# A gated product transposed by VectorE and a round trip through memory instead of by TensorE

## The chip, the cores and the metric

The kernel runs on one core of one Trainium2 chip. The metric is the device time of one execution in microseconds. Three runs of the kernel before gave 984.71, 983.18 and 981.78 us; the median is 983.18 us.

## What is computed

The input x has 128 x 32 rows of 512 numbers. The 128 samples of 32 rows each pass through a gated feed-forward layer with an adapter (a low-rank correction of rank 16, chosen per sample), are added back, and then pass through a mix of their 32 rows, with one of 16 matrices chosen per sample. Cut to what matters:

```
gate = x @ W_gate.T + 0.5 * B_gate[s] (A_gate[s] x)      # 512 -> 1376
up   = x @ W_up.T   + 0.5 * B_up[s]   (A_up[s] x)
act  = silu(gate) * up
down = act @ W_down.T + 0.5 * B_down[s] (A_down[s] act)  # 1376 -> 512
x = x + down
x = x + W[condition].T x          # per sample, over its 32 rows
```

All numbers are float32.

## The kernel before

**Tiles.** The 4096 rows are cut into 32 tiles of 128 rows (4 samples). All weights stay in SBUF. For precision each operand of a matmul is kept as two parts, hi (rounded to TensorE's fp32r by a ScalarE copy) and lo (the rest, by a VectorE subtraction), and each product takes three matmuls: hi with hi, hi with lo, lo with hi.

**One tile on TensorE.** `dense(i, j, g)` makes a third j of the gate (g = 0) or up (g = 1) values: 12 matmuls of 480 columns, into one of three PSUM banks. Its first columns hold the adapter's inner values; VectorE masks them (`t_mask`), TensorE transposes them (`t_transpose`), and `adapt(i, j, g)` adds the adapter with two matmuls. ScalarE makes `silu(i, j)` of the gate into act_sb and VectorE multiplies it with up in place (`mul(i, j)`, line 594). The product lies with rows on partitions and has to be turned before it can be the stationary side of the down matmuls. It has 11 chunks of 128 columns (the last has 96), handled in three batches of 3, 4 and 4: `act_transpose(i, b)` (line 790) is one TensorE transpose a chunk into the bank tr_ps, ScalarE's `act_t` copies that to at_hi, VectorE's `act_t` subtracts to at_lo, and `down(i, b)` (line 815) runs six matmuls a chunk into the two banks d_banks. After batch 2 the down adapter follows: `td_mask`, `td_transpose`, `td_t`, `adapt_down` (lines 834 and 836). VectorE's `h_sum` (line 639) adds x to d_banks, ScalarE and VectorE split the sum (`h_part`), `mix` multiplies it with the sample's matrix in three matmuls, and `out_sum` (line 648) makes the output rows.

**Order.** The order on each engine is written out by hand, in a function `step` for each engine; every engine works strictly in that order and waits on semaphores. Tiles overlap: a step i holds tile i's dense, adapt, down of batches 0 and 1, and tile i-1's batch 2, down adapter and mix. `down(i, 0)` writes d_banks from the start, so it waits for `at_done` of its batch, for `ad_done` (adapter weights) and for `h_done`, which h_sum of tile i-1 raises. The first tile's step also splits the weights; tiles 2 to 29 run in a loop of pairs, tiles 0, 1, 30 and 31 are written out.

**SP.** Every DMA is issued by SP, in one queue, in this order per tile: load_xt(i+2), four index reads and load_mix(i), four index reads, load_a(i+2) (adapters, 4 x 152 KB, waits for ad_done), load_x(i), load_b(i+2) (4 x 204 KB, waits for bd_done), store(i-1).

Of the kernel before, what the change touches and what calls it, by code (L numbers as in the profile page):

```python
# [38 lines left out]
P = 128  # L39
LORA_SCALE = 0.5  # L40
WARM_UP = 56


class Tile:
# [16 lines left out]
    def of_parity(self, k):  # L61

        return self.pair * k + k * (self.offset // 2 + 1)


def build(nc, x_rows, x_cols, w_gu, w_down, a_all, b_all, w_mix, indices, out):
# [7 lines left out]
    NS = 3  # L74
# [7 lines left out]
    BATCH = max(len(b) for b in batches)  # L82
# [8 lines left out]
    with ExitStack() as ctx:  # L91
# [31 lines left out]
        act_sb = sb("act_sb", [P, F])  # L123
# [10 lines left out]
        idx = sb("idx", [1, 2, indices.shape[2]], I32)  # L134
# [41 lines left out]
        mul_done = sem("mul_done")  # L176
        at_mm = sem("at_mm")
# [33 lines left out]
        slots = [stage[:, n, :] for n in range(4)]  # L211
        slots += [xr[:, n, :] for n in range(2)]
# [17 lines left out]
        def b_half(tile):  # L230

            return (slice(0, SR), slice(SR, P)) if tile.parity == 0 else (slice(SR, P), slice(0, SR))

# [25 lines left out]
        def _(sp):  # L259
# [7 lines left out]
            def adapters(tile):  # L267
                return [sp.value_load(idx[0:1, 0, bass.ds(tile.times(SAMPLES, s), 1)], min_val=0,
                                      max_val=a_all.shape[0] - 1) for s in range(SAMPLES)]
# [18 lines left out]
            def load_mix(tile, first=False):  # L288
                which = [sp.value_load(idx[0:1, 1, bass.ds(tile.times(SAMPLES, s), 1)], min_val=0,
# [59 lines left out]
            def step(i, more=True, head=False):  # L349
# [17 lines left out]
            step(Tile(0, TILES - 1), more=False)  # L367
# [16 lines left out]
        def _(act):  # L384
# [47 lines left out]
            def silu(tile, j, first=False):  # L432
                q = tile.times(NS, j)
                act.wait_ge(gate_mm, q + 1)
                if first:
                    act.wait_ge(w_done, ACT_PIECES)
                else:

                    act.wait_ge(at_mm, tile.times(NS, -1 if j == 0 else 0))
                nc.scalar.activation(act_sb[:, gu_cols(j)], gu_out(j, 0), ACT.Silu).then_inc(silu_done, 1)  # L440

            def act_t(tile, b, first=False):
                s = (tile.parity * NS + b) % 2
                act.wait_ge(at_mm, tile.times(NS, b + 1))
# [27 lines left out]
            def first_step(i):  # L472
# [20 lines left out]
                act_t(i, 0, first=True)  # L493
# [7 lines left out]
                act_t(i, 1, first=True)  # L501
# [8 lines left out]
            def step(i, nxt=True, second=False):  # L510
# [4 lines left out]
                act_t(i - 1, 2)  # L515
                t_t(i)
                if nxt:
                    a_gu(i + 1)
                silu(i, 0)
                silu(i, 1)  # L520
                if nxt:
                    b_slice(i + 1, 0)
                act_t(i, 0)
                a_down(i)
                if nxt:
                    b_slice(i + 1, 1)
                td_t(i - 1, first=second)
                silu(i, 2)
# [18 lines left out]
            act_t(last, 2)  # L547
# [4 lines left out]
        def _(dve):  # L552
# [42 lines left out]

            def act_t(tile, b):
                s = (tile.parity * NS + b) % 2
# [10 lines left out]
            def t_mask(tile, first=False):  # L608
# [4 lines left out]
                for g in range(2):  # L613
                    for d in range(2):
                        last = nc.vector.tensor_tensor(t_own[:, g, d, :], gu_ps[g][:, 0:SR], own[:], ALU.mult)
                last.then_inc(t_done, 1)

            def td_mask(tile, first=False):
# [3 lines left out]
                for d in range(2):  # L622
                    last = nc.vector.tensor_tensor(td_own[:, d, :], td_ps, own[:], ALU.mult)
                last.then_inc(td_done, 1)
# [26 lines left out]
            def first_step(i):  # L651
# [18 lines left out]
                act_t(i, 0)  # L670
# [6 lines left out]
                act_t(i, 1)  # L677
# [9 lines left out]
            def step(i, nxt=True, second=False):  # L687
# [3 lines left out]
                act_t(i - 1, 2)  # L691
                t_mask(i)
                t_t(i)
                if nxt:
                    a_gu(i + 1)
                td_mask(i - 1, first=second)
# [4 lines left out]
                act_t(i, 0)  # L701
# [12 lines left out]

            nc.vector.memset(own[:], 0.0).then_inc(own_zero, 1)
# [12 lines left out]
            step(Tile(0, TILES - 1), nxt=False)  # L728
            last = Tile(0, TILES - 1)
            act_t(last, 2)  # L730
# [7 lines left out]
        def _(pe):  # L738
# [45 lines left out]
            def act_transpose(tile, b, head=False):  # L784
                pe.wait_ge(mul_done, tile.times(NS, b + 1))
                if not (head and b == 0):
# [72 lines left out]
            def step(i, prev=True, head=False, second=False, tail=False):  # L859
# [28 lines left out]
                if tail:  # L888
                    act_transpose(i, 2)
                down(i, 1, head=head)  # L890
# [14 lines left out]
            step(last, tail=True)  # L905
# [50 lines left out]
```

## Time and profile before

| What | Value |
|---|---|
| Median of the runs | 983.18 us (981.78 to 984.71) |
| The profiled execution, span from first to last instruction | 980.3 us |
| TensorE busy | 961.5 us, 98% |
| VectorE busy | 461.9 us, 47% |
| ScalarE busy | 340.0 us, 35% |
| Mean granted TensorE clock | 0.992 |
| DMA | 81.03 MB, 83 GB/s |

The profiled execution has no time of its own besides its span; what a run takes outside first and last instruction is the difference to the median. In the rows, PE is TensorE's matmuls, PEld its weight loads, DVE is VectorE, ACT is ScalarE, SPq is the queue of SP. Matmuls overlap, so the distance from one start to the next is what one costs, not its duration.

### The profile page before, as it was taken

The numbers are of one execution on the slowest core, as the hardware profiler recorded it, in microseconds if no ns is written. First come the engines' busy times: TensorE is split into PE (matmuls) and PEld (weight loads), VectorE is DVE, ScalarE is ACT, GpSimd is POOL, SyncE is SP. The second block draws the span as 40 slices with busy tenths as digits, with TensorE's granted clock in tenths as the row PEclk, the third lists the DMA queues.
The fourth block names the chain that finished last, engine by engine and source line by source line (L and its number), as shares of the span: only waits on it lengthen the run. The fifth ranks groups of instructions, "written<-read, shape, count | busy, mean of one in ns | idle before, by whom it ended". The sixth has DMA issues, their size and how long they took to land.

```text
span 980.3 us, 16647 instructions
## 1 busy us (share of the span) xinstructions
PE 961.5 (98%) x5527; PEld 868.8 (89%) x5527; DVE 461.9 (47%) x870; ACT 340.0 (35%) x611; POOL 0.9 (0%) x7
## 2 busy tenths in 40 slices
PE   6989999999999999999999999999999999999998
PEld 5779999899899899899899899899898999998897
DVE  4854445344445344455344454344454444454433
ACT  4643334333334232334232334233334233343221
POOL 0000000000000000000000000000000000000000
PEclk9899999999999999999999999999999999999999
DMA  8854432334432434432434422434422334423300
GB/s 234 242 113 86 93 74 69 79 56 92 92 70 66 85 56 92 92 69 59 91 57 92 92 62 67 81 67 92 91 62 68 74 74 92 85 61 75 58 23 21
DMA packets 47521, 81.03 MB, mean 83 GB/s; under 512 B 12337, under 2 KB 31794, under 8 KB 45458
## 3 DMA queue, kind: packets, MB, share of 16 engines
q1 hardware_dynamic: 47506, 80.84, 38.0%
q8 instruction: 8, 0.13, 0.1%
q14 instruction: 7, 0.06, 0.0%
HBM read 72.42 MB, written 8.39 MB: 82 GB/s over the span
## 4 chain that ended last, share of the span: by engine, by line
PE 94%; DMA 2%; DVE 2%; SPq 1%; issue 0%; ACT 0%; ACTq 0%
PE d_banks L815 28%; PE gu_ps L767 17%; PE gu_ps L765 16%; PE gu_ps L764 16%; PE gu_ps L779 4%; PE gu_ps L781 4%; PE tr_ps L790 4%; DMA stage<-in_w_down 1%; DMA b_raw<-in_b_all 1%; PE d_banks L834 1%; PE d_banks L836 1%; PE t_bank L744 1%; PE mix_ps L847 1%; PE mix_ps L846 1%; PE mix_ps L848 1%; DVE b_gu L554 1%
## 5 line engine op out<-in xcount | busy, mean ns | idle before, releaser
L764 PE MATMUL gu_ps<-wgu_hi,xt_hi 128*128 128x480 f32 x768 | 300.1, 391 | 2.2 <-issue 1.3
L767 PE MATMUL gu_ps<-wgu_hi,xt_lo 128*128 128x480 f32 x768 | 293.2, 382 | 0.0
L765 PE MATMUL gu_ps<-wgu_lo,xt_hi 128*128 128x480 f32 x768 | 292.2, 381 | 0.0
L386 ACT ACTIVATE at_hi<-tr_ps 128x384 fp32r<-128x384 f32 (+2 forms) x128 | 55.3, 459 | 323.1 <-PE tr_ps L790 323.1
L764 PEld LDWEIGHTS gu_ps<-wgu_hi,xt_hi 128*128 128x128 f32 x768 | 145.1, 189 | 24.9 <-DVE wgu_lo L554 2.0
L554 DVE TENSOR_TENSOR at_lo<-tr_ps,at_hi 128x384 fp32r<-128x384 f32 (+2 forms) x128 | 63.8, 519 | 216.0 <-ACT at_hi L386 212.1
L767 PEld LDWEIGHTS gu_ps<-wgu_hi,xt_lo 128*128 128x128 f32 x768 | 144.6, 188 | 22.5
L765 PEld LDWEIGHTS gu_ps<-wgu_lo,xt_hi 128*128 128x128 f32 x768 | 145.0, 189 | 20.2
L815 PE MATMUL d_banks<-wd_hi,at_hi 128*128 128x256 f32 (+2 forms) x704 | 156.8, 303 | 0.6 <-DVE wd_lo L554 0.6
L815 PE MATMUL d_banks<-wd_lo,at_hi 128*128 128x256 f32 (+2 forms) x704 | 150.9, 295 | 0.0
L815 PE MATMUL d_banks<-wd_hi,at_lo 128*128 128x256 f32 (+2 forms) x704 | 150.8, 295 | 0.0
L554 DVE TENSOR_TENSOR b_gu<-b_raw,b_gu 64x960 fp32r<-64x960 f32 (+1 forms) x96 | 106.3, 1109 | 44.1 <-ACT b_gu L386 40.6
L815 PEld LDWEIGHTS d_banks<-wd_hi,at_hi 128*128 128x128 f32 (+1 forms) x704 | 118.7, 190 | 3.5 <-DVE wd_lo L554 0.9
L440 ACT ACTIVATE act_sb<-gu_ps 128x480 f32<-128x480 f32 (+1 forms) x96 | 53.2, 554 | 194.2 <-PE gu_ps L781 194.2
L815 PEld LDWEIGHTS d_banks<-wd_lo,at_hi 128*128 128x128 f32 (+1 forms) x704 | 118.0, 189 | 0.0
L815 PEld LDWEIGHTS d_banks<-wd_hi,at_lo 128*128 128x128 f32 (+1 forms) x704 | 117.9, 189 | 0.0
L386 ACT ACTIVATE b_gu<-b_raw 64x960 fp32r<-64x960 f32 (+1 forms) x96 | 92.4, 964 | 5.2 <-DMA b_raw<-in_b_all 4.0
L779 PE MATMUL gu_ps<-b_gu,tt_hi 128*128 128x480 f32 (+1 forms) x192 | 72.1, 376 | 5.2 <-DVE tt_lo L554 4.6
L594 DVE TENSOR_TENSOR act_sb<-gu_ps,act_sb 128x480 f32<-128x480 f32 (+1 forms) x96 | 60.7, 633 | 24.6 <-PE gu_ps L781 23.1
L781 PE MATMUL gu_ps<-b_gu,tt_lo 128*128 128x480 f32 (+1 forms) x192 | 71.4, 372 | 0.0
L639 DVE TENSOR_TENSOR xr<-d_banks,xr 128x512 f32<-128x512 f32 x32 | 22.1, 692 | 68.7 <-PE d_banks L836 68.7
L790 PE MATMUL tr_ps<-ident,act_sb 128*128 128x128 f32 (+1 forms) x352 | 53.9, 272 | 0.0
(61 smaller groups left out, 660.6 us busy)
## 6 DMA issues: line engine op xcount, KB each, us to landing
b_raw<-in_b_all SPq DMA_DIRECT2D x128, 204.0 KB, 5.8
a_raw<-in_a_all SPq DMA_DIRECT2D x128, 152.0 KB, 2.3
xt_raw<-in_x_cols SPq DMA_DIRECT2D x32, 256.0 KB, 6.6
xr<-in_x_rows SPq DMA_DIRECT2D x32, 256.0 KB, 2.9
out<-xr SPq DMA_DIRECT2D x32, 256.0 KB, 6.8
stage<-in_w_down SPq DMA_DIRECT2D x8, 256.0 KB, 4.4
mix_raw<-in_w_mix SPq DMA_DIRECT2D x128, 4.0 KB, 2.4
stage<-in_w_gu SPq DMA_DIRECT2D x8, 240.0 KB, 6.6
```

Of the source, the lines that this page charges most:

```text
L386: return nc.scalar.activation(dst, src, ACT.Copy)
L440: nc.scalar.activation(act_sb[:, gu_cols(j)], gu_out(j, 0), ACT.Silu).then_inc(silu_done, 1)
L554: return nc.vector.tensor_tensor(dst, src, his.bitcast(F32), ALU.subtract)
L594: nc.vector.tensor_tensor(s, gu_out(j, 1), s, ALU.mult).then_inc(mul_done, 1)
L639: nc.vector.tensor_tensor(rows, d_ps, rows, ALU.add).then_inc(h_done, 1)
L764: nc.tensor.matmul(ps, xt_hi[:, p, c, :], w_hi, start=(c == 0), stop=False)
L765: nc.tensor.matmul(ps, xt_hi[:, p, c, :], w_lo, start=False, stop=False)
L767: last = nc.tensor.matmul(ps, xt_lo[:, p, c, :], w_hi, start=False, stop=(j == 0 and c == HC - 1))
L779: nc.tensor.matmul(ps, tt_hi[:, g, :], b_gu[:, g, gu_cols(j)], start=False, stop=False, skip_group_check=(j == 0))
L781: nc.tensor.matmul(ps, tt_lo[:, g, :], b_gu[:, g, gu_cols(j)], start=False, stop=True, skip_group_check=(j == 0)).then_inc(up_mm if g else ...
L790: last = nc.tensor.transpose(tr_ps[0:r, P * n:P * (n + 1)], act_sb[:, P * k:P * k + r], ident[:])
L815: last = nc.tensor.matmul(d_banks[:, half, 0:cols.stop - cols.start], a[0:r, s, n, :], w[0:r, k, cols], start=(k == 0 and t == 0), stop=(k ...
```

## The change

From tile 1 on TensorE no longer transposes the product, apart from the last batch of the last tile. VectorE gets a step `turn(i, b)`: one transpose instruction that transposes each square of 32 x 32 of the batch's columns on its own, into a new buffer `blocks`, with the squares reordered by their place in the chunk. SP writes that buffer to a scratch tensor in memory (`put`), waits for it, and reads it back in four DMAs (`get`), one for each group of 32 partitions, so that the squares land in their transposed places in `at_raw`. That is the space of two of the four slots of `stage`, which is free once the weights are split. A semaphore of each of the two slots tells of the landing. ScalarE's and VectorE's `act_t` read at_raw in SBUF instead of tr_ps. Tile 0's batches, and batch 2 of tile 31, keep the old path (`act_t_bank`). In memory a piece is 32 numbers for each chunk of the batch: 384 or 512 bytes.

```diff
+            def put(tile, b):
+                n = len(batches[b])
+                sp.wait_ge(turned, tile.times(NS, b + 1 - NS))
+                s = (tile.parity * NS + b) % 2
+                sp.dma_start(turned_out[s, :, :, 0:n * Q], blocks[:, :, 0:n, :].rearrange("p k c j -> p k (c j)")
+                             ).then_inc(put_done, 16)
+
+            def get(tile, b):
+                s = (tile.parity * NS + b) % 2
+                n = len(batches[b])
+                sp.wait_ge(put_done, tile.times(16 * NS, 16 * (b + 1 - NS)))
+                for k in range(QUADS):
+                    sp.dma_start(at_raw[Q * k:Q * (k + 1), s, :, 0:n, :].rearrange("i q c j -> i q (c j)"),
+                                 turned_out[s, :, k, 0:n * Q].rearrange("(q i) m -> i q m", q=QUADS)
+                                 ).then_inc(moved[s], 16)
...
+            def turn(tile, b, second=False):
+                dve.wait_ge(mul_done, tile.times(NS, b + 1))
+                if not (second and b == 0):
+                    dve.wait_ge(put_done, tile.times(16 * NS, 16 * (b - NS)))
+                k0, n = batches[b][0], len(batches[b])
+                nc.vector.transpose(blocks[:, :, 0:n, :].rearrange("p k c j -> p c k j"),
+                                    act_sb[:, P * k0:P * (k0 + n)].rearrange("p (c k j) -> p c k j", k=QUADS, j=Q)
+                                    ).then_inc(turned, 1)
```

SP's step, with the puts and gets ahead of the larger loads:

```diff
                 if more:
                     which = adapters(i + 2)
+                put(i, 0)
+                get(i, 0)
+                put(i, 1)
+                get(i, 1)
+                if more:
                     load_a(i + 2, which)
                 load_x(i, first=head)
+                if not tail:
+                    put(i, 2)
+                    get(i, 2)
                 if more:
                     load_b(i + 2, which)
                 store(i - 1)
```

TensorE's step loses act_transpose, and down of batch 1 moves into the next step:

```diff
                 dense(i, 0, 0, head=head)
                 dense(i, 0, 1, head=head)
-                if prev:
+                if second:
                     act_transpose(i - 1, 2)
+                elif prev:
+                    down(i - 1, 1)
                 dense(i, 1, 0, head=head)
...
                 dense(i, 1, 1, head=head)
-                adapt(i, 1, 1)
-                act_transpose(i, 0, head=head)
-                dense(i, 2, 0, head=head)
                 if prev:
                     td_transpose(i - 1)
+                adapt(i, 1, 1)
+                if head:
+                    act_transpose(i, 0)
+                dense(i, 2, 0, head=head)
                 dense(i, 2, 1, head=head)
                 if prev:
                     adapt_down(i - 1)
                 adapt(i, 2, 0)
                 adapt(i, 2, 1)
-                act_transpose(i, 1, head=head)
+                if head:
+                    act_transpose(i, 1)
                 down(i, 0, head=head)
+                if head:
+                    down(i, 1, head=head)
                 if prev:
                     mix(i - 1, second=second)
```

VectorE's step (ScalarE's is moved in the same way: a_gu ahead of t_t, act_t(i, 0) behind td_t and the second b_slice):

```diff
                 mix(i - 1)
-                act_t(i - 1, 2)
                 t_mask(i)
-                t_t(i)
+                if second:
+                    act_t_bank(i - 1, 2)
+                else:
+                    act_t(i - 1, 2)
                 if nxt:
                     a_gu(i + 1)
+                t_t(i)
                 td_mask(i - 1, first=second)
                 mul(i, 0)
+                turn(i, 0, second=second)
                 if nxt:
                     b_slice(i + 1, 0)
+                a_down(i)
                 mul(i, 1)
-                act_t(i, 0)
-                a_down(i)
+                turn(i, 1, second=second)
+                td_t(i - 1)
                 if nxt:
                     b_slice(i + 1, 1)
-                td_t(i - 1)
+                act_t(i, 0)
                 h_sum(i - 1)
                 h_part(i - 1)
+                mul(i, 2)
+                if not tail:
+                    turn(i, 2, second=second)
                 act_t(i, 1)
-                mul(i, 2)
```

Smaller parts: `t_mask` and `td_mask` write their two copies in one instruction instead of two (a broadcast operand), act_sb is padded to 11 full chunks, the index table lies on two partitions, and silu waits for `turned` instead of `at_mm`.

## Rows read from the trace of the kernel before

**Rows 1.** The head of the page.

```profile
span 980.3 us, 16647 instructions
```

**Rows 2.** Busy times of a stretch: length, PE, PEld, DVE, ACT, POOL, clock, DMA share, GB/s.

```profile
82.00:911.00 829.00, 829.00 (x4796) 751.20 (x4796) 386.50 (x729) 281.08 (x504) 0.00 (x0) 1.00 0.37 77
```

**Rows 3.** Timeline of PE: the first matmul of tiles 2 and 30 (start, us).

```profile
82.63 0.38 PE L764 MATMUL gu_ps<-wgu_hi,xt_hi 128*128 128x480 f32 x1
...
910.68 0.38 PE L764 MATMUL gu_ps<-wgu_hi,xt_hi 128*128 128x480 f32 x1
```

**Rows 4.** The page: the chain that ended last, by engine.

```profile
PE 94%; DMA 2%; DVE 2%; SPq 1%; issue 0%; ACT 0%; ACTq 0%
```

**Rows 5.** Groups by shape: TensorE's transposes (count, busy us, mean ns, idle before).

```profile
L790 PE MATMUL tr_ps<-ident,act_sb 128*128 128x128 f32 x320 | 50.4, 272 | 0.0
```

**Rows 6.** The chain in order of time, 470 to 505 us: start, us, what.

```profile
490.14 0.44 PE tr_ps L790 x4
...
493.62 3.20 PE d_banks L815 x24
```

**Rows 7.** Timeline of PE ahead of down(i,0), i = 16.

```profile
518.55 0.28 PE L836 MATMUL d_banks<-b_dn,tdt_lo 128*128 128x256 f32 x1
...
519.33 0.38 PE L781 MATMUL gu_ps<-b_gu,tt_lo 128*128 128x480 f32 x1
519.55 0.60 PE L790 MATMUL tr_ps<-ident,act_sb 128*128 128x128 f32 x4
519.90 0.51 PE L815 MATMUL d_banks<-wd_hi,at_hi 128*128 128x256 f32 x2
```

**Rows 8.** Timeline of DVE in the same step: mul(i,0), a_down, h_sum.

```profile
509.31 0.59 DVE L594 TENSOR_TENSOR act_sb<-gu_ps,act_sb 128x416 f32<-128x416 f32 x1
...
514.40 0.89 DVE L554 TENSOR_TENSOR wd_lo<-a_raw,wd_hi 128x704 fp32r<-128x704 f32 x1 [0.26 <-ACT wd_hi L386]
...
518.97 0.69 DVE L639 TENSOR_TENSOR xr<-d_banks,xr 128x512 f32<-128x512 f32 x1 [2.06 <-PE d_banks L836]
```

**Rows 9.** Timeline of all engines near the end: TensorE goes on after VectorE.

```profile
974.00 0.29 DVE L554 TENSOR_TENSOR tdt_lo<-t_bank,tdt_hi 128x128 fp32r<-128x128 f32 x1 [1.49 <-ACT tdt_hi L386]
974.35 0.19 PEld L834 LDWEIGHTS d_banks<-b_dn,tdt_hi 128*128 128x128 f32 x1 [0.93 <-DVE tdt_lo L554]
...
974.58 0.28 PE L836 MATMUL d_banks<-b_dn,tdt_lo 128*128 128x256 f32 x1
```

**Rows 10.** Groups by shape: act_t of 3 chunks on VectorE and ScalarE.

```profile
L554 DVE TENSOR_TENSOR at_lo<-tr_ps,at_hi 128x384 fp32r<-128x384 f32 x64 | 35.7, 558 | 215.8 <-ACT at_hi L386 211.8
...
L386 ACT ACTIVATE at_hi<-tr_ps 128x384 fp32r<-128x384 f32 x64 | 31.5, 492 | 322.8 <-PE tr_ps L790 322.8
```

**Rows 11.** Timeline of SP's issues in the same step and the next.

```profile
515.47 1.92 SPq L275 DMA_DIRECT2D a_raw<-in_a_all  x4
517.64 0.33 SPq L302 DMA_DIRECT2D xr<-in_x_rows  x1
524.49 1.84 SPq L284 DMA_DIRECT2D b_raw<-in_b_all  x4
...
530.82 1.85 SPq L295 DMA_DIRECT2D mix_raw<-in_w_mix  x4
```

**Rows 12.** Answers for the tensors out and a_raw: issues, and times to landing.

```profile
L308 SPq DMA_DIRECT2D out<-xr x32: 343/373/421, 82.6 to 977.8; - x32
...
DMA to landing us min/median/max: 2.0/6.8/7.1
...
L275 SPq DMA_DIRECT2D a_raw<-in_a_all x128: 332/333/360, 5.1 to 901.4; - x128
...
DMA to landing us min/median/max: 2.1/2.3/7.4
```

**Rows 13.** Timeline of DVE in tile 1.

```profile
58.34 0.74 DVE L554 TENSOR_TENSOR at_lo<-tr_ps,at_hi 128x384 fp32r<-128x384 f32 x2
```

More of the change, by code:

```diff
@@ L176, in build @@
         mul_done = sem("mul_done")
+        pad_zero = sem("pad_zero")
+        turned = sem("turned")
+        put_done = sem("put_done")
+        moved = [sem(f"moved{n}") for n in range(2)]
         at_mm = sem("at_mm")
@@ L232, in b_half, with by_chunk, raw_chunks, moved_to @@
             return (slice(0, SR), slice(SR, P)) if tile.parity == 0 else (slice(SR, P), slice(0, SR))
+        def by_chunk(ap, n):
+            return ap[:, 0:n, :].rearrange("p c (q j) -> p c q j", j=Q)
+        def raw_chunks(s, n):
+            return at_raw[:, s, :, 0:n, :].rearrange("p q c j -> p c q j")
+        def moved_to(tile, b):
+            before, nth = (3, (1, 1, 2)) if tile.parity else (6, (2, 3, 3))
+            return tile.of_parity(MOVED * 3, MOVED * (nth[b] - before))
+        def twice(ap):
+            return ap.unsqueeze(1).to_broadcast([P, 2, SR])
         def gu_cols(j):
@@ L347, in _, with step @@
             load_b(t0 + 2, of_t2)
-            def step(i, more=True, head=False):
+            def step(i, more=True, head=False, tail=False):
                 if more:
@@ L430, in mix, with silu @@
                 hi(mix_hi[:], mix_raw[:]).then_inc(mix_hi_done, 1)
-            def silu(tile, j, first=False):
+            def silu(tile, j, first=False, second=False):
                 q = tile.times(NS, j)
@@ L492, in first_step @@
                     weights(n)
-                act_t(i, 0, first=True)
+                act_t_bank(i, 0, 1, first=True)
                 a_down(i, first=True)
@@ L500, in first_step @@
                 silu(i, 2, first=True)
-                act_t(i, 1, first=True)
+                act_t_bank(i, 1, 2, first=True)
                 xt(i + 1, first=True)
@@ L546, in _ @@
             last = Tile(0, TILES - 1)
-            act_t(last, 2)
+            act_t_bank(last, 2, NS + 1)
             td_t(last)
@@ L594, in mul, with act_t_bank @@
                 nc.vector.tensor_tensor(s, gu_out(j, 1), s, ALU.mult).then_inc(mul_done, 1)
-            def act_t(tile, b):
+            def turn(tile, b, second=False):
[6 more added lines that the diff above has]
+                                    ).then_inc(turned, 1)
+            def act_t(tile, b):
+                s = (tile.parity * NS + b) % 2
+                dve.wait_ge(at_hi_done, tile.times(NS, b + 1))
+                n = len(batches[b])
+                lo(by_chunk(at_lo[:, s], n), raw_chunks(s, n), by_chunk(at_hi[:, s], n)).then_inc(at_done, 1)
+            def act_t_bank(tile, b):
                 s = (tile.parity * NS + b) % 2
@@ L613, in t_mask @@
                 for g in range(2):
-                    for d in range(2):
-                        last = nc.vector.tensor_tensor(t_own[:, g, d, :], gu_ps[g][:, 0:SR], own[:], ALU.mult)
+                    last = nc.vector.tensor_tensor(t_own[:, g], twice(gu_ps[g][:, 0:SR]), twice(own[:]), ALU.mult)
                 last.then_inc(t_done, 1)
@@ L621, in td_mask @@
                     dve.wait_ge(tdt_mm, tile.times(1))
-                for d in range(2):
-                    last = nc.vector.tensor_tensor(td_own[:, d, :], td_ps, own[:], ALU.mult)
-                last.then_inc(td_done, 1)
+                nc.vector.tensor_tensor(td_own[:], twice(td_ps), twice(own[:]), ALU.mult).then_inc(td_done, 1)
             def t_t(tile):
@@ L782, in adapt, with act_transpose @@
                                  skip_group_check=(j == 0)).then_inc(up_mm if g else gate_mm, 1)
-            def act_transpose(tile, b, head=False):
+            def act_transpose(tile, b):
                 pe.wait_ge(mul_done, tile.times(NS, b + 1))
-                if not (head and b == 0):
+                if b > 0:
                     pe.wait_ge(at_done, tile.times(NS, b))
@@ L904, in _ @@
             last = Tile(0, TILES - 1)
-            step(last, tail=True)
+            step(last)
+            act_transpose(last, 2)
+            down(last, 1)
             down(last, 2, td_first=True)
```

80 lines of the change are left out of this document (49 added, 31 removed).

## The prediction, made before the change was run

> **What bounds the kernel now.** I read the head of the page first, then the busy times of a stretch, then the chain that ended last, then the timeline of each engine. The reader is to see one thing in all of them: TensorE never rests. The span is 980.3 us [rows 1]. From 82 to 911 us TensorE is busy for 829.00 of 829.00 us at the full granted clock of 1.00 (2.4 GHz), VectorE for 386.50 and ScalarE for 281.08 [rows 2]. In that stretch tile 2 starts at 82.63 and tile 30 at 910.68 [rows 3]: 28 tiles of 29.57 us. 94% of the chain is TensorE [rows 4]. So whatever leaves TensorE's queue comes off the time, unless a wait shows up behind it; and VectorE has room for more work.
>
> **What is removed.** There are 32 x 11 = 352 transposes of the product on TensorE; each lasts 272 ns by the row of its shape [rows 5]. That is not the price, as matmuls overlap. On the chain four of them take 0.44 us [rows 6], 0.11 us each, the slower first matmul behind them included. Fifteen stay (tile 0's eleven, and four in the last batch of tile 31), so 337 go: 337 x 0.11 = 37.1 us, or 1.21 us for a full tile. That leaves 29.57 - 1.21 = 28.36 us.
>
> The Trainium skill, "TensorE: Matmul & The Clock Gate", Part 4, states that a transpose on TensorE took some 275 ns in a kernel's context. By that figure an estimate of the gain would be 337 x 0.275 = 93 us. The row's duration agrees with it, the chain's spacing does not, and the measured spacing decides; the other reading is rival 5.
>
> **What is exposed.** down(i,0) also waits for h_done, because it writes the banks that h_sum of the tile before reads. Follow tile 16: the last adapt_down matmul starts at 518.55 and the last matmul of adapt(2,1) at 519.33; then come four transposes from 519.55, and down(i,0) at 519.90 [rows 7]. VectorE's h_sum starts at 518.97 and takes 0.69, so it ends at 519.66 [rows 8]: inside the transposes, at no cost. Without them down(i,0) could start at 519.55, and h_done comes 0.11 us later than that. TensorE then has to restart: near the end of the run tdt_lo ends at 974.29, the weight load that waits for it starts at 974.35, and the second matmul at 974.58 [rows 9], about 0.12 (this shape's spacing) behind the first, so work flows about 0.17 us after VectorE is done. That makes 0.11 + 0.17 = 0.28, and 0.30 with a second wait ahead of the weight load. Bounds: 0.1 (only the lateness of h_sum) to 0.45 (as much as the four transposes took). I take 0.30 for 28 tiles and 0.2 for tiles 1, 30 and 31, which stand outside the loop and have less register work ahead of h_sum: 28 x 0.30 + 3 x 0.2 = 9.0 us. Steady tile: 28.66 us.
>
> **Batch 0's round trip.** It must end before h_sum can start, since act_t(i,0) now stands ahead of h_sum on VectorE. Before, mul(i,0) ends at 509.31 + 0.59 = 509.90 and h_sum starts at 518.97 [rows 8], 9.07 us later; on TensorE only three transposes (0.33) vanish between them, so 8.74 us are left. The trip:
> - The block transpose. No row has one; the nearest is VectorE's subtraction over the same 128x384 elements, 558 ns [rows 10]. Bounds: 0.49 (ScalarE's copy of them, same rows) and twice the row, 1.1. I take 0.56, with 0.1 for its wait on the multiply: 0.66.
> - From the semaphore to SP's issue: 0.18, as from the end of wd_lo at 514.40 + 0.89 = 515.29 [rows 8] to the issue of a_raw at 515.47 [rows 11].
> - The landing of the put. A store takes 2.0 us at best (the last two have the queue to themselves) and 6.8 in the median, behind other transfers [rows 12]; these are the bounds. I take 2.0: the loads ahead of it in the queue are the small mix loads, landed by then.
> - 0.18 again, and four gets: four issues take 1.9 us [rows 11], so the last leaves 1.4 after the first and lands 2.3 later, the median of a_raw [rows 12] (its bounds 2.1 and 7.4): 3.7.
> - ScalarE 0.49 + 0.1, VectorE 0.56 + 0.05 [rows 10]: 1.2.
>
> Sum 0.66 + 0.18 + 2.0 + 0.18 + 3.7 + 1.2 = 7.92; margin 8.74 - 7.92 = 0.8 us. Past it, every 0.1 us late costs 0.1 us in about 30 tiles, 3 us in all, because h_sum, down(i,0) and mix queue behind act_t(i,0).
>
> Batch 0's pieces in memory are 32 x 3 x 4 = 384 bytes. The Trainium skill, "DMA: Bandwidth & Descriptors", Specifications, states that below 512 bytes the engines do a read-modify-write. No row here shows a store in such pieces. By that rule the put lands later, which is the case of rival 2.
>
> **Batches 1 and 2.** down(i,1) comes 5.3 us into the next tile (two dense passes of 12 x 0.22), down(i,2) at some 11.3 (3.2 for down(i,1) [rows 6], a third pass, two transposes). By the same durations the batches are back 4 and 3 us ahead of that. a_gu and t_t queue behind act_t(i,2) on both engines and are covered by that margin.
>
> **SP's queue.** A put or get that waits stops all that SP issues behind it. Per tile: 3 x (0.18 + 2.0 + 0.18 + 1.9) = 12.8; a_raw and xr 2.5 (515.47 to 517.97); from b_raw to the end of the mix loads 8.2 (524.49 to 532.67, out, xt and four index reads between) [rows 11]; four more index reads, some 3.3 (what that 8.2 holds beside issues). Sum 26.8 against 28.66: 1.9 to spare. Batch 0's put leaves at about 16.8 us of the tile (13.2 before, + 3.2 for down(i-1,1), - 0.4 for batch 2's transposes, + 0.8 for block transpose and issue), so load_a goes from 19 to 25 us and load_b from 28 to 33; with the landings of before, a_raw is 5 and b_raw 3 us ahead of use. The DMA engines carry 11 x 64 KB out and back, 1.44 MB or 50 GB/s more on 77 GB/s at a share of 0.37 [rows 2]: room enough.
>
> **The rest.** VectorE gains three block transposes (about 1.9 us a tile) and loses some 0.6 (mask pairs merged, one act_t form less); it idles half the time, so TensorE covers it. act_t reads SBUF instead of PSUM: taken as the same. In tile 1 the masks go ahead of act_t(0,2), which took 0.74 us ahead of them at 58.34 [rows 13] while TensorE stood waiting: minus 0.7. In tile 31 TensorE's transposes wait for batch 1's return, due about when mix ends: 0, at worst 1 us.
>
> **Sum.** 980.3 - 37.1 + 9.0 - 0.7 = 951.5 us of span. The median of the runs, 983.18, is 2.9 above the profiled span; so 954.4 us.
>
> **Rivals.**
> 1. The wait on h_done costs nothing (h_sum earlier, or weights loaded ahead of the wait): 954.4 - 9.0 = 945.4. Against it: h_sum follows adapt_down, whose place does not change. Chance 0.10.
> 2. Batch 0 returns up to 0.8 us past its margin, by its small pieces or a slow block transpose: 957 to 979, 24 us at the end of that. For it: the margin is under a microsecond, and two of its terms have no row of their own. Chance 0.18.
> 3. SP becomes the bound, and the kernel slower. The period is 20.8 plus the three landings of the puts: 6.0 by my values; from 7.9 on SP sets it, from 8.8 the tile takes as long as before. Batch 2's put is issued behind 864 KB of a_raw and xr. Should it land like the stores of before, 6.8, the tile takes 20.8 + 2.0 + 2.0 + 6.8 = 31.6 us, 2.0 more than now: 983 + 30 x 2.0 = 1043; with 4.8 for it there is no gain left. Against it: a_raw itself lands in 2.3, so its queue is short; the stores of before follow b_raw. Chance 0.15, from 986 up.
> 4. Between 2 and 3: 980 to 986. Chance 0.04.
> 5. The transposes are worth their duration: 954.4 - (337 x 0.272 - 37.1) = 900. The chain speaks against it. Chance 0.01.
>
> **The numbers.** The forecast has 0.52 and its own range is 949 to 960 (31 tiles with a wait of 0.1 or 0.45). Faster by over 0.3%, about what a measurement of this kernel can tell from no change, is 0.52 + 0.10 + 0.18 + 0.01 = 0.81; within it 0.04; slower 0.15. The range, 945 to 978, leaves out rivals 3 to 5.
>
> **What would show it.** Right: tiles 28.7 us apart; one new wait of TensorE in each, some 0.3 us, at down's first weight load, on VectorE's xr; ScalarE's at_hi waiting for the DMA into stage; SP waiting for VectorE about 2 us a tile. Rival 2: VectorE's h_sum starts right behind at_lo of batch 0 instead of 0.13 us after adapt_down. Rival 3: SP waits for its own puts alone. Wrong altogether: TensorE waits at down(i-1,1) or down(i-1,2), or a granted clock under 1.00 in the stretch.

## The result and the profile after

The changed kernel takes 960.18 us (median of four runs, 958.28 to 960.66), against 983.94 us for the kernel before in the same session: a ratio of 0.9757, with a 95% interval of 0.9741 to 0.9773. The profiled execution has a span of 958.8 us at a mean granted clock of 0.992.

First the head of the page after, the chain that ended last by engine, and a stretch that begins at tile 2's first matmul and ends at tile 31's (columns as in [rows 2]).

```profile
span 958.8 us, 16509 instructions
...
PE 94%; DMA 2%; DVE 2%; SPq 1%; issue 1%; ACT 0%; ACTq 0%; DVEq 0%
```

```profile
80.59:916.38 835.79, 833.22 (x4641) 747.03 (x4640) 444.31 (x726) 292.89 (x493) 0.00 (x0) 1.00 0.54 128
```

TensorE still makes 94% of the chain, as in [rows 4]. But it is no longer busy all the time: 833.22 of 835.79 us, where [rows 2] had 829.00 of 829.00; that is a gap of 0.09 us in each of 29 tiles. The wait behind it costs more than the gap shows, since the matmul ahead of it counts as busy for part of the wait. A tile takes 835.79 / 29 = 28.82 us, 0.75 less than the 29.57 of [rows 3]. VectorE does some 1.5 us more a tile and is still half idle: 444.31 of 835.79.

Three groups of the page show the new path (busy us, mean ns; idle before, and what ended it); the fourth is the new wait.

```profile
L441 ACT ACTIVATE at_hi<-stage 128x512 fp32r<-128x512 f32 (+1 forms) x92 | 54.8, 596 | 245.5 <-DMA stage<-turned 245.2
L908 PEld LDWEIGHTS d_banks<-wd_hi,at_hi 128*128 128x128 f32 (+1 forms) x704 | 119.6, 190 | 17.4 <-issue 14.2
...
L671 DVE STREAM_TRANSPOSE blocks<-act_sb 128x512 f32<-128x512 f32 (+1 forms) x92 | 61.3, 667 | 9.5
```

ScalarE waits 245.2 us for the gets, 2.7 us a batch, at no cost: it has nothing else to do. The line that costs is the middle one: the weight loads of down stand idle for 14.2 us that the profile calls "issue", since it finds no releaser; it is 31 times 0.46 us. The timeline of one step shows what it waits for (start, us, engine, line).

```profile
507.45 0.56 DVE L622 TENSOR_TENSOR at_lo<-stage,at_hi 128x384 fp32r<-128x384 f32 x1 [1.13 <-ACT at_hi L441]
...
508.53 0.28 PE L929 MATMUL d_banks<-b_dn,tdt_lo 128*128 128x256 f32 x1
...
508.94 0.69 DVE L721 TENSOR_TENSOR xr<-d_banks,xr 128x512 f32<-128x512 f32 x1 [0.94 <-PE d_banks L929]
...
509.31 0.37 PE L873 MATMUL gu_ps<-b_gu,tt_lo 128*128 128x480 f32 x1
...
509.75 0.30 PEld L908 LDWEIGHTS d_banks<-wd_hi,at_hi 128*128 128x128 f32 x2 [0.47 <-issue]
...
509.78 0.50 PE L908 MATMUL d_banks<-wd_hi,at_hi 128*128 128x256 f32 x2
```

Batch 0 is back at 507.45 + 0.56 = 508.01, 0.93 us before VectorE starts h_sum, which waits for adapt_down and not for the trip. h_sum ends at 508.94 + 0.69 = 509.63; down(i,0)'s weight load begins at 509.75 and its first matmul at 509.78, 0.47 us behind the matmul before it. In [rows 7] the next instruction followed that matmul after 0.22 us: the first of four transposes, which lay over this wait and are now gone.

SP's queue in the same step: three trips, and the loads between them.

```profile
500.97 0.56 SPq L345 DMA_DIRECT2D turned<-blocks  x1
503.41 1.76 SPq L354 DMA_DIRECT2D stage<-turned  x4
505.28 0.37 SPq L345 DMA_DIRECT2D turned<-blocks  x1
507.47 1.74 SPq L354 DMA_DIRECT2D stage<-turned  x4
509.46 1.98 SPq L303 DMA_DIRECT2D a_raw<-in_a_all  x4
511.82 0.33 SPq L330 DMA_DIRECT2D xr<-in_x_rows  x1
512.54 0.33 SPq L345 DMA_DIRECT2D turned<-blocks  x1
```

And what SP waits for in the whole run (us, times, longest):

```profile
SPq L354 <- DMA turned<-blocks: 186.2, 92, 4.1
SPq L345 <- DVE blocks L671: 68.2, 56, 7.4
```

It waits 186.2 / 92 = 2.0 us for a put to land, and 68.2 / 31 = 2.2 us a tile for VectorE. Not all of that is room: the wait occurs 56 times for 92 batches, as batch 1's put mostly finds SP still issuing batch 0's gets.

**Where the time went.** Summed over one steady tile, from one matmul's start to the next, the transposes that left give 0.95 us and three first matmuls of dense passes, which were slower behind a transpose, 0.24, together 1.19. The wait ahead of down(i,0) takes back 0.25. One of the three slow matmuls stood behind td_transpose, which is still there: its 0.08 comes back in adapt(1,1), which now follows td_transpose. And down's matmuls, which nobody touched, take 0.11 us more: the two matmuls on one stationary chunk (256 and 320 columns) start 267 ns after the two before them in batches 0 and 2, where it was 260. In the timelines of before and after, batch 2 of a tile:

```profile
535.26 0.42 PE L815 MATMUL d_banks<-wd_hi,at_lo 128*128 128x256 f32 x2
535.52 0.42 PE L815 MATMUL d_banks<-wd_hi,at_hi 128*128 128x256 f32 x2
535.78 0.42 PE L815 MATMUL d_banks<-wd_lo,at_hi 128*128 128x256 f32 x2
```

```profile
496.21 0.43 PE L908 MATMUL d_banks<-wd_hi,at_hi 128*128 128x256 f32 x2
496.48 0.43 PE L908 MATMUL d_banks<-wd_lo,at_hi 128*128 128x256 f32 x2
496.75 0.43 PE L908 MATMUL d_banks<-wd_hi,at_lo 128*128 128x256 f32 x2
```

The first fence is the kernel before (0.26 apart), the second the kernel after (0.27 apart).

### The profile page after: what moved, and what is told of

The parts are those of the page before. It is cut to its first block, busy times and chain, and to the rows that moved or that the text cites. A ratio compares the mean times of both kernels' runs of the same rounds, so it can differ in the third digit from the quotient of the medians.

```text
span 958.8 us, 16509 instructions
## 1 busy us (share of the span) xinstructions
PE 936.1 (98%) x5190; PEld 837.1 (87%) x5190; DVE 508.3 (53%) x837; ACT 342.1 (36%) x581; POOL 0.9 (0%) x7
## 2 busy tenths in 40 slices
DMA packets 125668, 125.24 MB, mean 131 GB/s; under 512 B 51442, under 2 KB 102132, under 8 KB 123604
## 4 chain that ended last, share of the span: by engine, by line
PE 94%; DMA 2%; DVE 2%; SPq 1%; issue 1%; ACT 0%; ACTq 0%; DVEq 0%
PE d_banks L908 30%; PE gu_ps L859 17%; PE gu_ps L856 17%; PE gu_ps L857 17%; PE gu_ps L871 4%; PE gu_ps L873 4%; DMA b_raw<-in_b_all 1%; DMA stage<-in_w_down 1%; PE d_banks L927 1%; PE d_banks L929 1%; PE mix_ps L940 1%; PE t_bank L836 1%; PE mix_ps L939 1%; PE mix_ps L941 1%; DVE b_gu L622 1%
## 5 line engine op out<-in xcount | busy, mean ns | idle before, releaser
L856 PE MATMUL gu_ps<-wgu_hi,xt_hi 128*128 128x480 f32 x768 | 292.6, 381 | 3.6 <-DVE wgu_lo L622 1.9
L441 ACT ACTIVATE at_hi<-stage 128x512 fp32r<-128x512 f32 (+1 forms) x92 | 54.8, 596 | 245.5 <-DMA stage<-turned 245.2
L908 PEld LDWEIGHTS d_banks<-wd_hi,at_hi 128*128 128x128 f32 (+1 forms) x704 | 119.6, 190 | 17.4 <-issue 14.2
L622 DVE TENSOR_TENSOR at_lo<-stage,at_hi 128x512 fp32r<-128x512 f32 (+1 forms) x92 | 58.3, 634 | 57.4 <-ACT at_hi L441 57.3
L871 PE MATMUL gu_ps<-b_gu,tt_hi 128*128 128x480 f32 (+1 forms) x192 | 75.3, 392 | 4.9 <-DVE tt_lo L622 4.3
L622 DVE TENSOR_TENSOR tt_lo<-t_bank,tt_hi 128x256 fp32r<-128x256 f32 x32 | 13.6, 425 | 116.8 <-ACT tt_hi L441 116.8
L671 DVE STREAM_TRANSPOSE blocks<-act_sb 128x512 f32<-128x512 f32 (+1 forms) x92 | 61.3, 667 | 9.5
```

Of the source, the lines that this page charges most:

```text
L441: return nc.scalar.activation(dst, src, ACT.Copy)
L622: return nc.vector.tensor_tensor(dst, src, his.bitcast(F32), ALU.subtract)
L671: nc.vector.transpose(blocks[:, :, 0:n, :].rearrange("p k c j -> p c k j"), act_sb[:, P * k0:P * (k0 + n)].rearrange("p (c k j) -> p c k j ...
L856: nc.tensor.matmul(ps, xt_hi[:, p, c, :], w_hi, start=(c == 0), stop=False)
L871: nc.tensor.matmul(ps, tt_hi[:, g, :], b_gu[:, g, gu_cols(j)], start=False, stop=False, skip_group_check=(j == 0))
L908: last = nc.tensor.matmul(d_banks[:, half, 0:cols.stop - cols.start], a[0:r, s, n, :], w[0:r, k, cols], start=(k == 0 and t == 0), stop=(k ...
```

## The experiments

Theory: the gain is what the transposes took in the queue (1.2 us a tile), less one exposed wait on h_done; the trip is hidden, with about a microsecond of room; SP has one to two microseconds a tile to spare. Rivals: the trip or SP sets the tile and the wait is only its shadow; and, for the 0.11 us, traffic or operand placement.

**The same kernel again.**

> The changed kernel again, as the base of the others of this job. Theory: the tiles repeat at 28.82 us, and what the first profile lost at the start (tile 2 begins at 80.59, about 2.4 us later than the sum had it) came from when the weights arrived in that execution; so the start of tile 2 moves by a microsecond or more from one profile to the next while the tile period stays. Rival: the change itself made the start slower, by its longer index and transfer work; then tile 2 begins at 80.6 again. Time 958 to 961.

Measured: 960.21 us (957.92 to 961.70), ratio 0.9766 [0.975, 0.9782]. The period is again 28.82; tile 2 begins at 77.99 us where the first profile had 80.59. In the twelve profiles of kernels with this start it lies between 77.5 and 80.7, at 79.2 in the mean. So the steady tile is the kernel's, and the start moves from one execution to the next. What differs can be read in tile 1: TensorE's longest wait, and two stretches of 4 us behind it (columns as in [rows 2], the third number from the end is the granted clock), first in the profiled execution of the kernel after, then in this run.

```profile
PE t_bank L836 <- DVE t_own L699: 4.8, 1, 4.8
60.00:64.00 4.00, 3.97 (x16) 3.60 (x17) 1.60 (x4) 0.90 (x2) 0.00 (x0) 0.50 1.07 144
64.00:68.00 4.00, 4.00 (x21) 3.83 (x21) 0.91 (x3) 0.81 (x2) 0.00 (x0) 0.76 0.71 98
```

```profile
PE t_bank L836 <- DVE t_own L699: 3.3, 1, 3.3
60.00:64.00 4.00, 4.00 (x23) 4.00 (x22) 0.00 (x0) 0.51 (x1) 0.00 (x0) 0.68 0.95 117
64.00:68.00 4.00, 4.00 (x21) 3.48 (x21) 2.92 (x5) 2.19 (x5) 0.00 (x0) 1.00 0.49 99
```

In the first, TensorE stands idle for 4.8 us, and from 59.1 us on the granted clock is at its lower level, 0.5 (1.2 GHz), for 6.8 us; in the second it stands idle for 3.3 us, and the clock is at 0.5 for 3.4 us from 59.2 on. Of the twelve profiles, the four with 6.8 us begin tile 2 at 79.6 to 80.7, the eight with 3.4 us at 77.5 to 79.9.

**The wait on h_done taken away.** adapt_down(i-1) goes ahead of the last dense pass of the step, so that h_sum ends long before down(i,0).

```diff
+                if prev:
+                    adapt_down(i - 1)
                 dense(i, 2, 1, head=head)
-                if prev:
-                    adapt_down(i - 1)
```

> adapt_down of the tile before is put ahead of the last dense pass instead of behind it, nothing else. Theory (the exposed wait): TensorE stops 0.33 us in each tile ahead of down(i,0), because h_sum ends too late; with adapt_down 2.6 us sooner h_sum starts right behind act_t of batch 0, some 0.9 us sooner, and the wait goes: tile period 28.49, 31 x 0.3 = about 9.5 us off, near 950.5. Rival: the loss of 0.33 us is the price of beginning down after another kind of matmul and of three semaphores, whoever raises them; then the period stays at 28.82 and the time at 960. A second rival: batch 0's return takes h_sum's place as the last to come, and only part goes (period 28.5 to 28.8).

Measured: 950.17 us (949.17 to 951.88), ratio 0.9665 [0.9651, 0.9679]; period 28.50, that is 0.32 less a tile, 10 us. Of the 0.32, 0.25 is the gap ahead of down(i,0), and 0.07 its first two matmuls: 267 ns here, 340 behind the wait, 352 behind the transposes in the kernel before. The timeline of its step:

```profile
502.31 0.56 DVE L622 TENSOR_TENSOR at_lo<-stage,at_hi 128x384 fp32r<-128x384 f32 x1 [1.22 <-ACT at_hi L441]
502.79 0.68 DVE L721 TENSOR_TENSOR xr<-d_banks,xr 128x512 f32<-128x512 f32 x1
...
504.08 0.38 PE L873 MATMUL gu_ps<-b_gu,tt_lo 128*128 128x480 f32 x1
504.30 0.43 PE L908 MATMUL d_banks<-wd_hi,at_hi 128*128 128x256 f32 x2
```

down(i,0) follows at 0.22 us, with no wait. h_sum now begins right behind at_lo of batch 0: in this version h_sum waits for the trip, but VectorE ends it at 503.47 and TensorE needs it at 504.30. This is the best version that was run; it beats the change by 10 us.

**Four idle transposes put back ahead of down(i,0).** They transpose the identity into a bank that nobody reads.

```diff
+                else:
+                    for _ in range(4):
+                        nc.tensor.transpose(tr_ps[:, 0:P], ident[:], ident[:])
                 down(i, 0, head=head)
```

> The changed kernel with four transposes of the identity matrix on TensorE ahead of down(i,0), whose results nobody reads: the cover that the change took away is put back. Theory: four transposes cost 0.44 us but hide the wait of 0.33, so a tile grows by 0.11 us to 28.93, 3.5 us in all, near 963.5. Rival (the gap ahead of down is no wait on h_sum): they cost their full 0.44 us a tile, period 29.26, 13.6 us in all, near 974.

Measured: 964.09 us (962.94 to 964.93), ratio 0.9806 [0.9793, 0.9819]; period 28.94, 0.12 more. Four transposes cost 0.44 us on the chain [rows 6], and here only 0.12: the rest lies over the wait. This is the other side of the run before, and it shows that the last four transposes of the step in the old kernel, too, cost little more than the wait that they covered.

**Adapter loads of 32 numbers.** From tile 3 on the adapters are stale; nothing else is changed. In short:

```diff
-                    sp.dma_start(a_raw[:, tile.parity, s, :], ...)
+                    sp.dma_start(a_raw[:, tile.parity, s, 0:32], ...)
...
-                    sp.dma_start(b_raw[at:at + RANK, :], ...)
+                    sp.dma_start(b_raw[at:at + RANK, 0:32], ...)
```

> The adapter loads from tile 3 on move only the first 32 numbers of each row (the same count of DMAs, 1.42 MB a tile less), so the later tiles compute with stale adapters; all else as in the changed kernel. Question: two matmuls of down, 256 and 320 columns, start 267 ns apart in the changed kernel and 261 to 263 in most of the kernel before; that is 0.11 us a tile, 3 us in all. Theory: it is the traffic of the DMA engines, which now lies beside down; with these loads gone the pair falls to 263 to 264 and a tile to about 28.74, near 957.5. Rival: it is where down now stands, between other work of ScalarE and VectorE; then the pair stays at 267 and the time at 960. The put of batch 2 no longer stands behind 864 KB, so its landing should fall from about 3 to about 2.2 us in both.

Measured: 959.96 us, ratio 0.9763 [0.975, 0.9776]; period 28.82, pairs of down 267 ns. Neither the steady tile nor the pace of down hangs on the traffic of these loads, so the theory of this run fell. Batch 2's put, which no longer stands behind 864 KB, landed in 2.4 us in the median instead of 3.0.

**SP given more to do.** The number that an index read fetches is not used here; it takes some 0.6 us of SP's time. Two reads, then four, stand ahead of put(i,0); in a third kernel the four stand behind the gets of batch 1.

```diff
+                for _ in range(2):        # 4 in the next two kernels
+                    sp.value_load(idx[0:1, bass.ds(i.times(SAMPLES, 0), 1)], ...)
                 put(i, 0)
```

> The changed kernel with two more index reads on SP in each tile, ahead of the put of batch 0, of some 0.64 us each; what they read is not used. In the profile SP waits for VectorE's block transposes about 1.5 us at batch 0 and 0.5 us at batch 2, 2.0 in a tile, and h_sum starts 1.1 us after batch 0 is back. Theory (the trip and SP's queue are both covered): 1.3 us more on SP are taken from its waits; period 28.82, 960, no change beyond 1 us. Rival (SP's order is already the bound, or the trip's return): the tile grows by up to 1.3 us, near 998.

> The same with four more reads, 2.6 us, ahead of the put of batch 0. Theory: SP's work of a tile is 28.82 - 2.0 = 26.8 us; with 2.6 more it is 29.4, longer than the tile, so SP sets the period: 29.4 us, 16 us more in all, near 976. Rival 1 (only batch 0's return counts): it comes 2.6 - 1.5 = 1.1 us later, just inside its margin: no change, 960. Rival 2 (every microsecond on SP counts): 960 + 30 x 2.6 = 1037.

> The same four reads, but behind the gets of batch 1, ahead of load_a: batch 0's trip in the same tile is not delayed. Theory (SP's sum sets the period): the same 29.4 us a tile as with the reads ahead of the put, 976 within 3 us. Rival (it matters which batch is held up): batch 2 has some 3 us to spare, so nothing moves, 960.

Measured: two reads 962.70 us (962.03 to 965.35), ratio 0.9795 [0.9776, 0.9814], periods in the loop from 28.8 to 29.5; four reads 990.65 us, 1.0085 [1.006, 1.0111]; four reads later 991.86 us, 1.0104 [1.007, 1.0138], both with a mean period of 29.9. From the page of the kernel with four reads, the chain that ended last by engine and by line:

```profile
SPq 51%; DMA 26%; issue 14%; PE 8%; DVE 2%; ACT 1%; ACTq 0%; DVEq 0%
DMA turned<-blocks 24%; SPq L354 14%; SPq L317 7%; SPq L296 6%; SPq L404 5%; SPq L312 5%; SPq L303 5%; SPq L323 5%; PE d_banks L911 3%; SPq L292 1%; SPq L336 1%; PE gu_ps L860 1%; PE gu_ps L859 1%; PE gu_ps L862 1%; SPq L330 1%
```

The chain has changed hands: TensorE is 8% of it, SP and the landing of its puts (24%) most of the rest. TensorE's new wait in that kernel and SP's wait for its puts there, then SP's wait for VectorE in the one with two reads:

```profile
PEld d_banks L911 <- DVE at_lo L625: 44.0, 30, 2.8
```

```profile
SPq L354 <- DMA turned<-blocks: 202.3, 92, 3.9
```

```profile
SPq L345 <- DVE blocks L674: 11.9, 3, 6.3
```

With two reads SP waits for VectorE three times in the run, not 56 times: it has no room left, and some of the tiles are already longer than 28.82 us. I had expected no change beyond 1 us of them; it is 2.5. Of four reads I expected 976 us; they took 15 us more ahead of the put and 16 behind the gets. That they cost nearly the same in either place says that it is SP's sum that decides, not which batch is held up. From the last mix load to put(i,0) SP takes 2.68 us with its own four reads, 3.89 with two more and 5.00 with four more (medians), so four reads are 2.3 to 2.4 us. 29.9 less that is 27.5 us: when SP sets the pace, it is busy or waiting for its own puts for 27.5 us a tile, and the change has 1.3 us to spare in the mean of the tiles. I had reckoned with 26.8. SP waits 202.3 us for its puts in the kernel with four reads, not 186.2 as above, which is 0.5 us a tile of the difference: batch 2's put now lands in 3.6 to 3.7 us in the median. By this sum one more read a tile would be free, three would not; neither was run.

**No trip at all.** Puts and gets are left out, and act_t reads what lies in the stage slots as soon as the block transpose is done; the turned batches are stale.

```diff
-                put(i, 0)
-                get(i, 0)
-                put(i, 1)
-                get(i, 1)
...
-                act.wait_ge(moved[s], moved_to(tile, b))
+                act.wait_ge(turned, tile.times(NS, b + 1 - NS))
```

> The changed kernel without the puts and gets: VectorE still transposes the squares, but nothing moves through memory, and act_t reads what lies in stage as soon as the block transpose is done. Theory (the trip is hidden whole): period 28.82 and 960 as before, since h_sum still waits for adapt_down; the margin ahead of h_sum grows from 1.1 to several us. Rival (the trip costs something in every tile, by its traffic or SP's order): the time falls; by up to 3 us if it is the traffic of the round trip that puts two matmuls of down 267 ns apart instead of 261.

Measured: 959.36 us (957.71 to 960.39), ratio 0.9756 [0.974, 0.9772]; period 28.82. The trip is hidden as a whole: without 44 MB of traffic and without SP's waits the kernel takes the same time, with the same wait at down and pairs of 267 ns.

**The pieces in memory.** Every batch moves all four chunk places; batch 0's put then goes out in 128 rows of 2048 bytes, not in 512 pieces of 384.

```diff
-                n = len(batches[b])
+                n = BATCH
```

> The kernel after, with all four chunk places moved in every round trip, so that batch 0, which has three chunks, goes in pieces of 512 bytes like the others and not of 384. In the kernel after batch 0's put landed 2.4 us after its issue and that of batch 1 2.1 to 2.2. By the theory that the piece's length sets this, batch 0's put lands in 2.1 to 2.2 us too and the gap between its return and VectorE's addition grows by 0.2 to 0.3 us; by the rival, that the place in the step sets it (what else is moved at that time), it stays at 2.4. The time is 960 within 1.5 us by both, since the trip of batch 0 has about 1.1 us of room as it is.

Measured: 959.33 us (957.90 to 960.68), ratio 0.976 [0.9738, 0.9781]; period 28.82. The page's rows of DMA issues (KB, median us to landing), of after and of this kernel:

```profile
turned<-blocks SPq DMA_DIRECT2D x61, 256.0 KB, 2.4
stage<-turned SPq DMA_DIRECT2D x244, 64.0 KB, 1.9
...
turned<-blocks SPq DMA_DIRECT2D x31, 192.0 KB, 2.4
```

```profile
turned<-blocks SPq DMA_DIRECT2D x92, 256.0 KB, 2.1
stage<-turned SPq DMA_DIRECT2D x368, 64.0 KB, 1.9
```

Batch 0's put alone went from 2.42 to 2.05 us, though it carries a third more, and SP's issue of it from 0.56 to 0.35; batch 1's stayed at 2.10. The gap between batch 0's return and h_sum grew by 0.3 us, as expected. So the form of the pieces sets it, not the place in the step. Length and number changed together (31 x 384 packets fewer on the page: 113764 against 125668), so this run does not say which of the two it is.

**Another place for the turned batches.** Two kernels move at_hi and at_lo, and some of their neighbours, in SBUF. In the first they lie 128 bytes below their place in the kernel before, since act_sb is allocated behind them and t_own, tt_hi, tt_lo and own ahead of them (not shown); in the second, whose act_sb is 32 numbers shorter, 2048 above it. In the kernel after it was 2176.

```diff
-        act_sb = sb("act_sb", [P, FC * P])
+        act_sb = sb("act_sb", [P, F])            # second kernel
```

> The kernel after, with its on-chip tensors laid out in another order, so that the transposed batches at_hi and at_lo lie 128 bytes below the place they had in the kernel before, and not 2176 bytes above it; no instruction is changed. In down's batches 0 and 2 two matmuls start 267 ns apart, where they took 260 in the kernel before, which makes 0.11 us a tile. Theory of the place: the pairs go back to 260 ns, the period from 28.82 to 28.71 and the time from 960.2 to 957. Rival, that the place has nothing to do with it: pairs 267, period 28.82, time within 1.5 us of 960.2.

> The kernel after, with act_sb at its old length of 1376 numbers, so that at_hi and at_lo lie 2048 bytes above their place in the kernel before and not 2176; the last batch's block transpose is split into two instructions for that (chunks 8 and 9, then the 96 columns of chunk 10), which VectorE, with 2.4 us of idle time ahead of its work on returned batches, takes in. With the tensors 128 bytes below their old place the pairs of down had stayed at 267 ns; both places tried so far are odd multiples of 128 bytes away from the old one. Theory that alignment within 256 bytes sets the pace: pairs of batches 0 and 2 back at 260 ns, period 28.71, time 957. Rival, that it does not: 267, 28.82 and 959 to 961.

Measured: the first 958.87 us (958.08 to 961.09), ratio 0.9762 [0.9739, 0.9784], period 28.82, pairs 267. The second 957.31 us (955.06 to 958.10), ratio 0.9733 [0.9718, 0.9748]; mean period from tile 2 to tile 30 28.74 us. Its timeline in batch 2 of a tile:

```profile
493.22 0.42 PE L914 MATMUL d_banks<-wd_lo,at_hi 128*128 128x256 f32 x2
493.48 0.42 PE L914 MATMUL d_banks<-wd_hi,at_lo 128*128 128x256 f32 x2
493.74 0.42 PE L914 MATMUL d_banks<-wd_hi,at_hi 128*128 128x256 f32 x2
```

0.26 again. In the kernel before, nearly all pairs are 260 ns in batches 0 and 2, and 270 and 263 in turn in batch 1; after, and at 128 bytes below, nearly all are 266 or 267; in this kernel the two patterns of the kernel before are back, mixed over the batches. The second pattern has the same mean as 267, so only the batches at 260 gain. So the theory holds in its sign and nearly in its size (0.09 of 0.11 us a tile, 2.9 us of time). The first of the two kernels misled: it took the place to be out of the question, because it was as far from a multiple of 256 bytes as after was. The second kernel splits one block transpose in two as well, which gives VectorE work and no engine less; a run with the split alone is missing. Why the pattern is 260 in one batch and 270/263 in another stays open.

**The start.** On the version with the early adapt_down, ScalarE and VectorE handle tile 1's mask, first adapter slice and first products ahead of the other slices. ScalarE's part:

```diff
-                for j in range(NS):
+                act_t_bank(i, 2, NS)
+                b_slice(i + 1, 0)
+                t_t(i + 1)
+                for j in range(1, NS):
```

> The version with tile 0's adaptation matmuls ahead of the first gate and up product of chunk range 2 (950.17 us; steady period 28.50 us), and in the first step tile 1's mask, the first chunk's adapter slice and its first products on ScalarE and VectorE moved ahead of the remaining slices. In the traces so far TensorE stands idle for about 4.9 us in tile 1 and then has the lower clock (0.5) for 3.4 to 6.8 us. Theory: the products of tile 1 come too late because ScalarE and VectorE work through the slices first; then tile 2 begins 4 to 6 us earlier than its 77.5 to 80.6, the period stays at 28.50, and the time is 944 to 946 us. Rival: what comes late in tile 1 are the weights and TensorE only stands somewhere else; then tile 2 begins within 1 us of where it did, and the time is 949 to 951.

Measured: 952.34 us (951.71 to 953.76), ratio 0.9693 [0.9676, 0.971], against 950.17 without it, so it is no faster: tile 2 begins at 80.70, where it was 79.92. TensorE's longest wait from 40 to 85 us in the version without it and in this one:

```profile
PE t_bank L836 <- DVE t_own L699: 3.8, 1, 3.8
```

```profile
PE d_banks L932 <- DVE tdt_lo L624: 6.8, 1, 6.8
```

The wait moved, from t_transpose at 60 us to adapt_down at 72, and grew; the granted clock is at 0.5 for 6.8 us there, where it was 3.4. Its chain goes back to ScalarE, ahead of tdt_hi, in the timeline of the changed start:

```profile
67.75 0.90 ACT L441 ACTIVATE b_gu<-b_raw 64x832 fp32r<-64x832 f32 x1 [8.05 <-DMA b_raw<-in_b_all]
...
69.24 0.25 ACT L441 ACTIVATE tdt_hi<-t_bank 128x128 fp32r<-128x128 f32 x1
```

ScalarE waits 8 us for tile 2's adapter rows, and what tile 0's down adapter needs is queued behind them. So my theory fell. The rival is right that late data set the start, but the data are the adapters' and not the weights. tdt_hi, which does not need them, could go first; that wasn't tried.

## Why the prediction came out as it did

The time is inside the range and just outside the likeliest case's own 949 to 960. The span was forecast at 951.5 and is 958.8: 7.3 us more. Point by point:

1. **What leaves TensorE's queue.** Forecast 1.21 us a tile, measured 1.19. Taking the price from the chain's spacing and not from the 272 ns of [rows 5] was right; rival 5 is gone. The Trainium skill, "TensorE: Matmul & The Clock Gate", Part 4, has about 275 ns for a transpose, and the trace agrees on the duration; what removing one gives back here is 0.11 us, or 1.19 for eleven.
2. **The exposed wait.** Forecast 0.30, measured 0.32 by the run that removes it. Rival 1 is gone: h_sum does end later than down could start. The profile lists it as "issue", not on VectorE's xr as I wrote; the timeline of both engines is what shows it.
3. **Down's own pace: the step that was missing.** I priced what was removed and what waits, and took every matmul that stays as it was. A buffer before at_hi grew, at_hi moved by 2176 bytes, and down became 0.11 us a tile slower: 29 x 0.11 = 3.2 us from tile 2 to tile 31. The run with act_sb at its old length gives 0.09 of it back. With point 1's 0.02 and point 2's 0.02 it makes the steady tile 28.82 us instead of 28.66, some 4.6 us over the 29.
4. **The start.** Tile 2 began at 82.63 [rows 3]. Its start now comes ahead of down(1,1), which takes 3.2 us [rows 6], and by the forecast tile 1 loses seven transposes (0.8), gains a wait (0.2) and has its masks earlier (0.7): 78.1. It is 80.59 in the profiled execution and 79.2 in the mean of the twelve with this start, so some 1.4 of these 2.4 us is the execution's, with its long wait and its low clock in tile 1; the other 1 us stays open. The forecast took the start of a single execution for the kernel's. The 2.4 and the 4.6 of point 3 make 7.0 of the 7.3. In the other direction, the median lies 1.4 us above the profiled span and not the 2.9 that I carried over; so the median misses by 5.8, and that it misses by less than the span is luck. An execution on record here takes 1.8 to 2.2 us more than its span, so about 1 us of the 2.9 was not time outside the first and last instruction: the profiled execution before was quicker than the median.
5. **Batch 0's trip.** Forecast margin 0.8, measured 0.6 to 1.35, 1.15 in the median. Rival 2 did not come about, though its price was there: the put of small pieces landed in 2.42 instead of 2.0. Other terms paid for it: the gets landed in 1.9 in the median and not 2.3, the four issues took 1.76 and not 1.9. The block transpose, which no row of before had, took 0.58 against the 0.56 taken from its nearest row. The Trainium skill, "DMA: Bandwidth & Descriptors", Specifications, has pieces below 512 bytes pay a read-modify-write; the run with whole rows agrees in the direction (2.42 to 2.05 us) and cannot tell length from number.
6. **SP.** Forecast a sum of 26.8 and 1.9 us to spare; the runs with reads give 27.5 and 1.3. The mis-sized term is the landing of the puts: 2.4, 2.1 and 3.0 in the median of batches 0, 1 and 2 (3.6 to 3.7 for batch 2 with four reads), for which I had 2.0 each; terms that were too large hid part of it, as the four index reads that I had at 3.3 and that took 2.7. Batch 2's comes behind a_raw and xr, as rival 3 feared, but reached 4.4 at most, 5.0 in the other profiles, and not 6.8. The rival's mechanism is real, as four reads show: with some 2.35 us more on SP the kernel is slower than the one before. SP was 1.3 us from setting the tile, and some 2 us from taking the whole gain.

## What to carry to other kernels

An instruction that leaves a full engine is worth its spacing on the chain, and less by what it used to hide: look up what the next instruction waits for before counting the gain, and move that wait's source earlier (here one line, 10 us). An engine queue that carries round trips is a second bound with its own sum per tile, landings included; keep that sum beside the one of the busiest engine. And a buffer that grows moves all buffers behind it: compare the spacing of instructions that were not changed as well.

## What the chip showed that I had not expected

- The pace of down's matmuls went with the place of their stationary operand in SBUF, by up to 3%: pairs of 267 ns with at_hi at 128 bytes below or 2176 above its old place, 260 or 270/263 (the same mean as 267) at the old place and at 2048 above.
- A put of 512 pieces of 384 bytes took SP 0.56 us to issue and 2.42 to land; one of 128 rows of 2048 bytes 0.35 and 2.05, with a third more data.
- A trip out to memory and back for a batch, with its landings and issues, took 7.0 us from SP's issue of the put (500.97) to the end of at_lo (508.01) for batch 0 above, and cost TensorE nothing as long as SP had its 1.3 us.
